# Order of TensorE's work in a half step of causal attention: two scores, maximum block, half sums

## The edit

In each half step the second score is issued directly behind the first, ahead of the maximum block; in the second half also ahead of the stages of the output in the last quad. The order of the fills of the ring stays, and no instruction is added or dropped.

```diff
                 scores(L, g, u, 0)
+                scores(L, g, u, 1)
                 max_blocks(0)
-                scores(L, g, u, 1)
                 sums_before(0)
                 if u in rows_at and (more or not rows_at[u][0]):
                     max_rows(L, g + rows_at[u][0], rows_at[u][1])
                 scores(L, g, u, 2)
+                scores(L, g, u, 3)
                 max_blocks(1)
                 if not more and u >= OUT_STEP:
                     out_stages(L, u - OUT_STEP, EARLY)
-                scores(L, g, u, 3)
                 sums_before(1)
```

## The program it belongs to

```python
scores = jnp.einsum('bhtd,bhsd->bhts', q, k) / scale
causal = jnp.tril(jnp.ones((t, t), dtype=bool))
scores = jnp.where(causal, scores, -jnp.inf)
probs = jax.nn.softmax(scores, axis=-1)
attn = jnp.einsum('bhts,bhsd->bhtd', probs, v)
out = attn.transpose(0, 2, 1, 3).reshape(b, t, N_HEADS * D_HEAD)
return out @ Wo + bo
# ...
x = _layernorm(x + attn0(x)); x = _layernorm(x + ffn0(x))
x = _layernorm(x + attn1(x)); x = _layernorm(x + ffn1(x))
```

## The kernel as it stood

| | |
|---|---|
| runs | 1084.63, 1084.77, 1074.95 us |
| the profiled execution: its own time, its span | 1083.81 us, 1082.0 us |
| mean granted clock of TensorE | 0.944 |
| busy over the span: PE, DVE, ACT, POOL | 978.3, 775.7, 712.9, 166.5 us |
| busy from 200 to 300 us, in the first attention: PE, DVE, ACT | 95.18, 93.30, 88.25 us |
| busy from 660 to 760 us, in the second: PE, DVE, ACT | 94.64, 93.84, 87.14 us |
| exponentials (L928), all | 593.3 us in 1152 |
| reductions of maximum blocks (L1075), all | 633.0 us in 576 |

### Profiler output for the unedited kernel

How to read it: one execution, slowest core, us unless ns; L and a number is a source line. 1 busy time by engine, 2 the same in 40 slices (tenths; PEclk the granted TensorE clock), 3 DMA queues, 4 the chain that set the end, 5 groups by cost and what they waited for, 6 DMA issues and landing times.

```text
span 1082.0 us, 22917 instructions
## 1 busy us (share of the span) xinstructions
PE 978.3 (90%) x8800; PEld 396.4 (37%) x8800; DVE 775.7 (72%) x1078; ACT 712.9 (66%) x1368; POOL 166.5 (15%) x323
## 2 busy tenths in 40 slices
PE   6488999999999999997688999999999999999996
PEld 3122333333233334464222332333333344445444
DVE  5988999989989963336999899899899833302202
ACT  2145888888988877743357889888888887322210
POOL 6311002112111311321100121112102212000000
PEclk9557999999999989997689999999999999999998
DMA  6650101001011000006300110110100000000000
GB/s 206 227 179 38 32 21 34 21 27 39 13 35 36 5 2 1 1 2 218 96 2 16 32 39 12 36 32 9 46 21 20 2 2 2 1 0 1 20 1 19
DMA packets 38039, 41.74 MB, mean 39 GB/s; under 512 B 4272, under 2 KB 36272, under 8 KB 37808
## 3 DMA queue, kind: packets, MB, share of 16 engines
q1 hardware_dynamic: 36080, 32.72, 9.7%
q10 hardware_dynamic: 1856, 7.61, 1.9%
HBM read 26.29 MB, written 13.63 MB: 37 GB/s over the span
## 4 chain that ended last, share of the span: by engine, by line
PE 63%; DVE 25%; issue 7%; ACT 2%; DMA 1%; SPq 1%; POOL 0%; DVEq 0%; POOLq 0%; ACTq 0%
DVE maxp L1075 20%; PE OT L680 16%; PE ST L651 13%; PE ST L862 10%; PE MX L616 6%; PE OT L672 5%; PE MX L799 2%; PE MX L622 2%; PE MX L748 2%; PE ST L813 1%; ACT work L928 1%; PE ST L851 1%; PE ST L572 1%; PE MX L767 1%; PE OT L791 1%
## 5 line engine op out<-in xcount | busy, mean ns | idle before, releaser
L928 ACT ACTIVATE work<-ST 128x512 f32<-128x512 f32 (+1 forms) x1152 | 593.3, 574 | 145.9 <-PE ST L651 135.5
L1075 DVE TENSOR_REDUCE maxp<-MX 128x2 f32<-128x1024 f32 (+2 forms) x576 | 633.0, 1159 | 44.2 <-PE MX L622 32.5
L680 PE MATMUL OT<-work,Vq 128*32 128x256 f32 x3072 | 249.3, 397 | 0.0
L616 PE MATMUL MX<-Kn,Qn 48*128 48x512 bf16 (+3 forms) x768 | 186.7, 377 | 46.2 <-DVE maxp L1075 38.6
L651 PE MATMUL ST<-Qn,Kn 51*128 51x512 bf16 (+3 forms) x768 | 216.1, 358 | 2.7 <-ACT work L928 2.5
L651 PE MATMUL ST<-Qr,Kr 51*128 51x512 bf16 (+3 forms) x512 | 146.8, 365 | 0.0
L616 PE MATMUL MX<-Kr,Qr 48*128 48x512 bf16 (+3 forms) x512 | 127.5, 367 | 16.7 <-DVE maxp L1075 16.7
L862 PE MATMUL ST<-work,W 128*128 128x512 f32 x256 | 110.2, 593 | 0.0
L651 PEld LDWEIGHTS ST<-Qn,Kn 51*128 51x128 bf16 x768 | 58.8, 96 | 133.8 <-ACT work L928 101.9
L680 PEld LDWEIGHTS OT<-work,Vq 128*32 128x32 f32 x3072 | 61.0, 109 | 105.4 <-issue 59.9
L672 PE MATMUL OT<-work,Vq 128*32 128x512 f32 (+3 forms) x1024 | 93.3, 461 | 1.9 <-POOL work L480 1.9
(11 more groups left out here) (105 smaller groups left out, 646.1 us busy)
## 6 DMA issues: line engine op xcount, KB each, us to landing
Kr<-k_all SPq DMA_DIRECT2D x64, 96.0 KB, 2.4
Qn<-q_all SPq DMA_DIRECT2D x48, 96.0 KB, 2.3
Kn<-k_all SPq DMA_DIRECT2D x48, 96.0 KB, 2.4
W<-pack ACTq DMA_DIRECT2D x1, 3658.0 KB, 14.6
q_all<-O SPq DMA_DIRECT2D x8, 384.0 KB, 2.6
k_all<-O SPq DMA_DIRECT2D x8, 384.0 KB, 3.3
q_all<-O SPq DMA_DIRECT2D x8, 256.0 KB, 3.0
k_all<-O SPq DMA_DIRECT2D x8, 256.0 KB, 3.3
```

Of the source, the lines that this page charges most:

```text
L616: mm = pe.matmul(dst[h], Q[rows, a, at + i * P:at + (i + 1) * P], K[rows, a, k * CH:k * CH + width], start=True, stop=k < c)
L680: mm = pe.matmul(OT[32 * j:32 * j + 32, cols], Vq[:, tile, j, :], probs[:, u % SLOTS, j, cols], start=(tile == 0 and part == 0), stop=Fals ...
L928: act.activation(probs[:, u % SLOTS, j, 0:WIDTH[u]], ST[:, fill % RING, 0:WIDTH[u]], ACT.Exp).then_inc(s_exp, 1)
L1075: dve.reduce_max(maxp[:, c % 2, heads, k].rearrange("p (a h) -> p h a", h=2), MX[:, 2 * (b % BUFS):2 * (b % BUFS) + 2, 0:pairs * width].re ...
```

## On the chip

Faster: a run takes 0.5% less time than it did.

The changed kernel takes 1074.63 us (median of 20 executions, 1072.98 to 1078.94); the kernel before takes 1082.20 us (median of 20, 1074.22 to 1090.18). The ratio is 0.995, with a 95% interval of 0.9927 to 0.9973: half a per cent faster. The executions of before spread over 16 us, with 12 of the 20 above 1080 us, those of after over 6 us; the spread follows the granted clock of TensorE, and the half per cent can't be understood without it.

The account below looks back on a forecast made before the run. Three engines run nearly level in attention, VectorE taken as tightest; only its waits, some 33 us, could shorten the end. About a third back, 10 us, less a few for the new order, gave 1075 us, between 1054 and 1097.

Parts of the forecast that it names:

- the sum: Whole kernel: about 10 us of VectorE's attention waits saved, less a few for the new order, giving about 1075 us.
- A third of VectorE's waits comes back, 10 us: Attention: VectorE waits some 33 us over about 700 us; about a third, 10 us, was expected back.
- VectorE has the least slack: Attention: VectorE about 93% busy, three engines nearly level; only VectorE's waits can shorten the end.
- the stall it was read from: A maximum block with both buffers unread delays the second score; ScalarE runs dry 0.70 us in one case.
- an undisturbed half step: Attention half step without stalls: TensorE needs 1.11 us, ScalarE 1.07, VectorE 1.08; the change saves TensorE little there.
- The rival that the prediction named: At 64 row and sum copies, ring-slot waits starve VectorE, 0.27 us each: 17 us, about 1102; over 1% slower had 0.23.

Follow-up runs that it names:

- only the tail's order changed: Kernel before, with only a step's fourth score moved ahead of the last quad's output stages: 1076.68 us, ratio 0.9969.
- only the loop's order changed: Kernel before, with both scores ahead of the maximum block in both half steps, output stages still before the fourth score: 1080.72 us, ratio 1.0001.

## Looking back

### Why the prediction was right in its number and wrong in its reasons

The forecast was 1075 us, 10 us below the time then known, for one reason: VectorE, 93% busy in attention, would wait less for maximum blocks. Measured were 1074.63 us for 1082.20 before, ratio 0.995. The number holds, by luck: the reason doesn't, and what made the difference is not in the forecast. The 1084.63 us that the sum started from is one of the slower executions of before; later ones had a median of 1077.50 us. The chances leaned to the wrong side as well: the outcome, within 1%, had 0.34, while 0.43 went to a gain of over 1%, though the forecast's own 10 us are 0.9%.

**The main cause of the measured outcome is TensorE's granted clock, not shorter waits.** The times of the kernel before follow the clock: of 52 executions with listed clocks, 22 took more than 1080 us, all at a mean clock of 0.947 or less, and 30 took less than 1079 us, all at 0.948 or more. Of the 20 of the changed kernel none took more than 1078.94 us, and one had a clock of 0.947 or less. In the comparison that was measured, 12 of the 20 executions of before lay above 1080 us. At an equal mean clock of 0.952 the change is worth 1.4 us (1076.07 to 1074.68), at 0.956 0.9 us (1074.26 to 1073.37), of the 7.6 us between the medians; against the median of the 52 the difference is 2.9 us. Two traces of the same kernel before show one place of the loss: at the end of the first layer's attention one spent 13 us at 1.2 GHz (clock 0.50) and took 54.62 us for the stretch, the other, at 2.4 GHz, 48.67 us; that is 5.95 of the 8.0 us between the two. Both traces of the changed kernel show full clock and 46.8 us there.

**Why the changed kernel lost its clock less often was not found.** The drop began 2 us after a wait of TensorE of 1.27 us for the last row maxima, but the changed kernel has that wait too, longer, and kept its clock there. With the wait cut to 0.5 us in the old order, 3 of 12 executions still took 1081 us and more. With only the tail's order changed, 3 of 12 lay above 1080 us, and a 3 us stretch at half clock showed at the end of the second layer. With only the loop's order changed, both ends ran at full clock in the trace, yet executions spread over 8 us. By the clock, 7 of 12 executions lay at 0.947 or less with the tail's order alone and 3 of 12 with the loop's alone, against 1 of 20 with both; and with both but for 12 of a quad's 72 half steps it was 9 of 12. So the tail's order alone does not account for it, and 12 executions of each are too few to say what does. The Trainium skill, page "TensorE: Matmul & The Clock Gate", section "HAM oscillation — how this bites in real kernels", tells of a kernel that is throttled again because its matmuls wait for transfers between bursts of work. In the trace a drop does follow a wait, of 1.27 us, but waits as long or longer at the same place, 1.27 us in the second trace of before and 1.49 us in the changed kernel, were followed by none; that the wait decides is not shown here.

**"A third of VectorE's waits comes back, 10 us" failed.** In a quad of the loop VectorE's waits for masked maximum blocks rose from 4.4 to 5.1 us, and the quad from 88.74 to 89.65 us; six such quads cost 5.5 us. Three steps of the argument were wrong. First, it said that VectorE has the least slack, so that only its waits can shorten the end; by the rows before, TensorE was at least as full, 95.18 us busy in 100 for VectorE's 93.30, and an undisturbed half step took 1.11 us for a maximum block's 1.08; and 3.7 us came back where VectorE has no maximum blocks (below). Secondly, the stall it was read from did not go: where a maximum block waits for VectorE, ScalarE held two scores for one, but the next pair then came 1.83 us later and it still ran dry for 0.74 us, where it had been 0.70. Over a quad its waits for scores were 8.2 us before and 8.1 after. Thirdly, an undisturbed half step stayed at 1.11 us: a score that goes earlier did not bring the maximum blocks any earlier.

**The rival that the prediction named is what the loop does, at a third of its price.** It said that the second score's wait for a bank of the ring would now hold back the maximum block, for 17 us in all, to 1102 us, which lay outside the range it gave. TensorE's waits for ScalarE at a score rose from 0.4 to 3.4 us a quad, and the loss is 5.5 us in six quads. The prediction placed it behind the copies of rows and sums. It lies elsewhere: with the old order put back in just the 12 first halves of a quad's 72 half steps that follow a half step without sums, the quad fell from 89.65 to 88.65 us and those waits to 0.4 us. There three scores in a row fill the three banks, the fourth must wait for an exponential, and VectorE idles 1.15 us for 0.55 behind it, in one such place; with the old order in those halves it idled 0.55 us there again. With the first halves alone reordered a quad costs 1.25 us more than before.

**The gain that the order does bring was not in the forecast.** At the end of the last quad there are no maximum blocks, but the change also puts the fourth score of a step ahead of the transposes and products of the output. The ends of the two layers' attention fell from 48.66 to 46.79 us each, 3.7 us together, and they do so when this one line is moved alone (46.78 us). The diff shows this move; the sum counted VectorE's waits alone, and so put nothing down for it.

So what the traces fix is +5.5 us in six quads and -3.7 us in two ends, 1.7 us slower net, while at equal mean clocks the change comes out 0.9 to 1.4 us faster. The rest, some 3 us, must lie in the first quads of the layers and between them, where the clock is low for long stretches. Part of it seems to be the order's: from the first copy of row maxima to that of chunk 3, the first quad of layer 0 took 80.60 us in the second trace of the changed kernel, at a mean clock of 0.74 (83.47 us in the first, at 0.69), and 82.92 and 82.25 us in the two traces of before, at 0.74 and 0.75; that of layer 1 took 81.36 us in both traces of the changed kernel, at 0.77, and 81.62 and 82.26 us before, at 0.81 and 0.79. No run tested this by itself, so how much is the order's and how much the clock's stays open.

### What to carry to other kernels

Where an engine waits in program order, look at what stands behind each wait: work that feeds a busy engine should not be put behind a wait for another, least of all where the ring in between has just been filled by several pieces in a row. Read a change line by line for what it does in the stages where its main subject is absent; here the only gain that a run of its own bears out, 3.7 us, was in the stage without maximum blocks. Compare executions at an equal granted clock, or sections of the trace at full clock, before half a per cent is put down to an order of instructions.

### What the runs showed of the hardware

- One and the same program on one core took 1073.9 to 1086.5 us, and longer the lower its mean granted clock, 0.957 to 0.940 (52 executions). The sections at full clock repeat far better: quads took 88.72 to 88.75 us in all four traces that have the old order of the loop.
- A drop to half clock (1.2 GHz for 2.4) came 2 us after a wait of TensorE of 1.27 us, and lasted some 13 us in one trace and over 3 us in another, though the engine was busy throughout; in the second trace of before the same wait of 1.27 us was followed by none.
- Matmuls on the two halves of the rows overlapped in either order: a half step with two scores and a maximum block's pair took 1.11 us whether the second score went ahead of the pair or behind it, and before, a score and the pair behind it started 0.01 us apart.
